# The seam between self attention and the first mixture of experts: two tanh behind the exponentials, four split products among the last batches, and the first routing in another order

**Profile.** How to read it: one execution, slowest core, us unless ns; L and a number is a source line. 1 busy time by engine, 2 the same in 40 slices (tenths; PEclk the granted TensorE clock), 3 DMA queues, 4 the chain that set the end, 5 groups by cost and what they waited for, 6 DMA issues and landing times.

```text
span 514.6 us, 10941 instructions
## 1 busy us (share of the span) xinstructions
PE 460.7 (90%) x3689; PEld 344.3 (67%) x3714; DVE 376.9 (73%) x958; ACT 273.3 (53%) x521; POOL 320.6 (62%) x525
## 2 busy tenths in 40 slices
PE   5778888999998699899999989998989997979995
PEld 4665566666775487587667866686858775756673
DVE  5458777899987569968856777777857887567763
ACT  2224566777784575475475446444663456433552
POOL 6895889889778385546735574546644763364553
PEclk9888799999998899999999999999999999898998
DMA  6520000040101000020000000000000000000000
GB/s 168 131 70 2 1 2 3 3 115 3 54 3 55 1 0 1 1 52 0 2 1 0 2 1 1 0 0 0 0 1 1 1 2 20 2 0 22 0 23 20
DMA packets 19338, 9.81 MB, mean 19 GB/s; under 512 B 6519, under 2 KB 18776, under 8 KB 19288
## 3 DMA queue, kind: packets, MB, share of 16 engines
q1 hardware_dynamic: 17848, 8.84, 6.4%
q10 hardware_dynamic: 1440, 0.33, 0.3%
HBM read 8.12 MB, written 1.05 MB: 18 GB/s over the span
## 4 chain that ended last, share of the span: by engine, by line
PE 49%; DVE 20%; POOL 14%; issue 10%; ACT 4%; DMA 1%; POOLq 0%; DVEq 0%; another core or an unknown queue 0%; ACTq 0%
PE PS L1823 9%; PE PS L1825 8%; PE PS L1824 7%; DVE work L1362 4%; POOL HLO L614 4%; PE PS L1672 3%; PE PS L1678 3%; DVE work L1367 2%; PE PS L1667 2%; PE PS L1640 2%; POOL grstd L631 2%; PE PS L1712 2%; PE PS L1722 1%; PE PS L1878 1%; PE PS L1655 1%
## 5 line engine op out<-in xcount | busy, mean ns | idle before, releaser
L614 POOL TENSOR_TENSOR HLO<-work,HHI 128x512 fp32r<-128x512 f32 x112 | 145.0, 1297 | 134.9 <-ACT HHI L859 130.1
L866 ACT ACTIVATE work<-PS 128x512 f32<-128x512 f32 x112 | 66.9, 598 | 93.8 <-PE PS L1825 89.8
L1362 DVE TENSOR_TENSOR work<-work,PS 128x512 f32<-128x512 f32 x104 | 71.0, 683 | 49.8 <-ACT work L866 19.4
L859 ACT ACTIVATE HHI<-work 128x512 fp32r<-128x512 f32 x111 | 69.8, 629 | 43.1 <-DVE work L1367 43.0
L1367 DVE TENSOR_TENSOR work<-PS,work 128x512 f32<-128x512 f32 x112 | 77.2, 691 | 13.6 <-POOL HLO L614 5.8
L1079 DVE TENSOR_REDUCE nmax<-PS 128x4 f32<-128x512 f32 x64 | 42.3, 684 | 8.3 <-PE PS L1640 7.9
L727 ACT ACTIVATE EX<-PS 128x512 f32<-128x512 f32 x64 | 34.8, 602 | 13.2 <-PE PS L1655 13.0
L1823 PE MATMUL PS<-HHI,W0H_down 128*128 128x512 f32 x72 | 35.0, 486 | 1.6 <-DVE work L1362 1.4
L1823 PE MATMUL PS<-H2H,W0H_gate 128*128 128x512 f32 (+1 forms) x72 | 31.9, 444 | 0.7 <-ACT work L866 0.7
L1823 PE MATMUL PS<-H2H,W0H_up 128*128 128x512 f32 (+1 forms) x72 | 29.5, 410 | 2.9 <-DVE work L1367 2.9
L1824 PE MATMUL PS<-HLO,W0H_down 128*128 128x512 f32 x72 | 28.5, 396 | 0.0
(11 more groups left out here) (359 smaller groups left out, 1202.6 us busy)
## 6 DMA issues: line engine op xcount, KB each, us to landing
X<-in_x_dram SPq DMA_DIRECT2D x4, 256.0 KB, 7.1
raw<-in_L_ffn_e_gate_dram SPq DMA_DIRECT2D x1, 1024.0 KB, 5.6
raw<-in_L_ffn_e_up_dram SPq DMA_DIRECT2D x1, 1024.0 KB, 7.8
out_dram<-X SPq DMA_DIRECT2D x4, 256.0 KB, 2.3
ctx_nat<-in_ctx_dram SPq DMA_DIRECT2D x2, 308.0 KB
raw<-in_L_ffn_We_gate_dram SPq DMA_DIRECT2D x1, 512.0 KB, 4.0
raw<-in_L_ffn_We_up_dram SPq DMA_DIRECT2D x1, 512.0 KB, 3.9
raw<-in_L_ffn_We_down_dram SPq DMA_DIRECT2D x1, 512.0 KB, 4.2
```

The lines of the kernel that those rows point to most:

```text
L614: pool.tensor_tensor(HLO[t][:], HH[k % 2][:], HHI[t][:].bitcast(F32), ALU.subtract).then_inc(m_sem["lo"], 1)
L859: act.activation(HHI[turn_of(m, g, k)][:], HH[k % 2][:], ACT.Copy).then_inc(S["hi"], 1)
L866: act.activation(SG[c % 2][:], PS[:, c % 2, :], ACT.Silu).then_inc(S["silu"], 1)
L1362: dve.tensor_tensor(SG[c % 2][:], SG[c % 2][:], PS[:, 4, :], ALU.mult).then_inc(S["scaled"], 1)
```

**Old kernel.**

| | before |
|---|---|
| median of 3 runs | 514.7 us (513.88 to 521.57) |
| profiled execution, its own time | 516.37 us |
| its span in the trace | 514.6 us |
| TensorE busy in matmuls | 460.7 us, 90% |
| VectorE busy | 376.9 us, 73% |
| GpSimd busy | 320.6 us, 62% |
| ScalarE busy | 273.3 us, 53% |
| mean granted TensorE clock | 0.968 |
| chain that ended last, by engine | TensorE 49%, VectorE 20%, GpSimd 14%, issue 10%, ScalarE 4% |

**Computes.**

```python
h = rmsnorm(X, norm1_w)
q = (h @ wq).reshape(B, S, N_HEADS, D_HEAD)
k = (h @ wk).reshape(B, S, N_HEADS, D_HEAD)
v = (h @ wv).reshape(B, S, N_HEADS, D_HEAD)
scores = jnp.einsum('bshd,bthd->bhst', q, k) * scale
attn = jax.nn.softmax(scores, axis=-1)
ctx = jnp.einsum('bhst,bthd->bshd', attn, v).reshape(B, S, d)
X = X + ctx @ wo
h2 = rmsnorm(X, norm2_w).reshape(B * S, d)
logits = h2 @ router_w
probs = jax.nn.softmax(logits, axis=-1)
topw, topi = jax.lax.top_k(probs, TOP_K)
topw = jax.nn.softmax(topw, axis=-1)
combine = jnp.sum(jax.nn.one_hot(topi, N_EXPERTS, dtype=h2.dtype) * topw[..., None], axis=1)
shared = swiglu(h2, sh_gate, sh_up, sh_down)
gate = jnp.einsum('td,edf->etf', h2, e_gate)
up = jnp.einsum('td,edf->etf', h2, e_up)
eout = jnp.einsum('etf,efd->etd', jax.nn.silu(gate) * up, e_down)
spec = jnp.einsum('etd,te->td', eout, combine)
moe_out = (shared + spec).reshape(B, S, d)
```

**Patch.** On ScalarE, the first group's two tanh move from between the exponentials of batches 14 and 15 to behind the work of their slots. On TensorE, the gate products of chunks 0 and 1 (`first_gate`) and their up products (`first_up`) move out of the chunk loop into the slots of the last batches, and with them the transposes of group 1's tokens and of the first routing weights. On VectorE, the last batch's normalisation (`context`) now stands behind the first group's weights in pieces. On GpSimd, the inverse root of the last group's token scales becomes a step of its own at chunk 1, and the update of X waits for the first group's logits less their maximum. The steps of the second routing get other chunk numbers on all four engines. The arithmetic is the same.

```diff
--- before.py
+++ after.py
@@ -573,7 +573,9 @@
...
                 step(pool.tensor_tensor(a_, a_, c_, ALU.add))
-                inverse_root(rstd[:, at], a_, b_)
+
+            def root_of_token_scales(lo, n):
+                inverse_root(rstd[:, lo:lo + n], p_a[:, 0:n], p_b[:, 0:n])
                 pool.sem_inc(r_sem[0]["scale"], 1)
...
@@ -591,7 +593,9 @@
...
             token_scales(GB, 2 * GB)
+            root_of_token_scales(GB, 2 * GB)
             low_tokens(0, 0)
+            pool.wait_ge(r_sem[0]["e1"], 2)
             for b in range(0, 2 * GB, 2):
...
@@ -650,7 +654,8 @@
...

-            mixtures(pool, chunks, by_chunk((1, lambda: low_tokens(0, 1)), (2, lambda: low_tokens(0, 2)), (4, lambda: low_tokens(0, 3))), {}, matching)
+            mixtures(pool, chunks, by_chunk((1, lambda: root_of_token_scales(3 * GB, GB)), (3, lambda: low_tokens(0, 1)), (6, lambda: low_tokens(0, 2)),
+                                            (8, lambda: low_tokens(0, 3))), {}, matching)
             rest(1, G, G * NCH[1] + OFF[1][0], -1)
...
@@ -804,10 +809,6 @@
...
                     exp(of(0), 1)
-                if of(1) == B - 1:
-                    tangents(0)
-                if of(0) == B - 1:
-                    tangent_of_two(0)
                 if of(4) is not None:
...
@@ -825,8 +826,11 @@
...
                     turned_tokens(0, 0)
+                if of(1) == B - 1:
+                    tangents(0)
                 if of(0) == B - 1:
                     scaled_tokens(1)
+                    tangent_of_two(0)
                     scaled_tokens(2)
...
@@ -922,9 +926,9 @@
...

-            mixtures(act, chunks, by_chunk(*turns(0, turn), (0, lambda: turned_weights(0, 4, 0, GB)),
-                                           (0, lambda: turned_tokens(0, 1)), (1, lambda: turned_tokens(0, 2)), (2, lambda: scaled_tokens(3)),
-                                           (3, lambda: turned_tokens(0, 3)), (6, lambda: tangents(1)), (11, lambda: tangent_of_two(1)),
+            mixtures(act, chunks, by_chunk(*turns(0, turn), (0, lambda: turned_tokens(0, 1)),
+                                           (0, lambda: turned_weights(0, 4, 0, GB)), (1, lambda: turned_tokens(0, 2)), (3, lambda: scaled_tokens(3)),
+                                           (5, lambda: turned_tokens(0, 3)), (8, lambda: tangents(1)), (11, lambda: tangent_of_two(1)),
                                            (15, lambda: turned_weights(1, 5, GB, 2 * GB)), (16, lambda: turned_weights(2, 5, 3 * GB, GB))),
...
@@ -1235,16 +1239,16 @@
...
                     values_apart(of(5))
+                if of(1) == B - 1:
+                    weights_in_place(0)
+                    weights_in_pieces(0)
+                    lower_pieces(0)
                 if of(1) is not None:
...
                     row_maximum(of(3), 3)
-                if of(1) == B - 1:
-                    weights_in_place(0)
-                    weights_in_pieces(0)
-                    lower_pieces(0)
                 if of(1) is not None:
...
@@ -1505,8 +1509,8 @@
...
             mixtures(dve, chunks, by_chunk(*turns(0, turn, 9), (2, lambda: logits_of_group(1)), (3, lambda: logits_of_group(2)),
-                                           (5, lambda: logits_of_group(3)), (5, lambda: less_largest(1)), (6, lambda: indices(GB, 10)),
-                                           (7, lambda: places(1, 10, B)), (9, lambda: difference_of_two(1)), (10, lambda: difference_summed(1)),
+                                           (5, lambda: indices(GB, 10)), (7, lambda: logits_of_group(3)), (7, lambda: less_largest(1)),
+                                           (8, lambda: places(1, 10, B)), (9, lambda: difference_of_two(1)), (10, lambda: difference_summed(1)),
                                            (12, lambda: weights_in_place(1)), (13, lambda: weights_in_pieces(1)), (14, lambda: lower_pieces(1))),
...
@@ -1744,14 +1748,43 @@
...

+            S = m_sem
+            H2_0 = H2H[:, 0:GT], H2L[:, 0:GT]
+
+            def split_product(bank, high, low, x_high, x_low, start=True, stop=True):
+
+                pe.matmul(PS[:, bank, :], high, x_high, start=start, stop=False)
+                pe.matmul(PS[:, bank, :], high, x_low, start=False, stop=False)
+                return pe.matmul(PS[:, bank, :], low, x_high, start=False, stop=stop)
+
+            def first_gate(c):
+
+                pe.wait_ge(r_sem[0]["low"], 2)
+                pe.wait_ge(halved, 1)
+                pe.wait_ge(b_sem["max"], 4 * B - 1 + c)
+                split_product(c, W0H[0][:, c, :], W0L[0][:, c, :], *H2_0).then_inc(S["g"], 1)
+
+            def first_up(c):
+
+                pe.wait_ge(halved, 2)
+                pe.wait_ge(b_sem["exp"], 4 * B - 1 + c)
+                split_product(2 + c, W0H[1][:, c, :], W0L[1][:, c, :], *H2_0).then_inc(S["u"], 1)
+
             def slot(of):
...
                     scores_t(of(1), 2)
+                if of(1) == B - 1:
+                    scores_t(of(1), 3)
+                if of(0) == B - 1:
+                    turn_tokens(0, 1)
+                    turn_weights(0, 4, 0, GB)
                 if of(0) is not None:
                     project_out(of(0))
-                if of(1) is not None:
+                if of(1) == B - 1:
+                    first_gate(1)
+                elif of(1) is not None:
                     scores_t(of(1), 3)
...
@@ -1775,9 +1808,14 @@
...
                         denominators(of(1), j)
+                if of(1) == B - 1:
+                    first_up(0)
+                    first_up(1)
                 if of(2) is not None:
...
                     scores_t(of(2), 1)
+                if of(2) == B - 1:
+                    first_gate(0)
                 if of(4) is not None:
...
@@ -1812,17 +1850,7 @@
...

-            pe.wait_ge(b_sem["max"], 4 * B)
-            pe.wait_ge(r_sem[0]["low"], 2)
             pe.wait_ge(halved, 3)
-
-            S = m_sem
-
-            def split_product(bank, high, low, x_high, x_low, start=True, stop=True):
-
-                pe.matmul(PS[:, bank, :], high, x_high, start=start, stop=False)
-                pe.matmul(PS[:, bank, :], high, x_low, start=False, stop=False)
-                return pe.matmul(PS[:, bank, :], low, x_high, start=False, stop=stop)

...
@@ -1864,12 +1892,10 @@
...
                         pe.wait_ge(S["silu"], base + c)
-                    split_product(c % 2, WH[m][0][:, c, :], WL[m][0][:, c, :], xh, xl).then_inc(S["g"], 1)
-                    if not (start and c < 2):
+                        split_product(c % 2, WH[m][0][:, c, :], WL[m][0][:, c, :], xh, xl).then_inc(S["g"], 1)
                         pe.wait_ge(S["hid"], base + c)
-                    split_product(2 + c % 2, WH[m][1][:, c, :], WL[m][1][:, c, :], xh, xl).then_inc(S["u"], 1)
+                        split_product(2 + c % 2, WH[m][1][:, c, :], WL[m][1][:, c, :], xh, xl).then_inc(S["u"], 1)
                     if start and c == 0:
-                        turn_weights(0, 4, 0, GB)
                         pe.wait_ge(consts, 3)
...
@@ -1973,8 +1999,8 @@
...
             pe.wait_ge(wqv_in, 16)
-            mixtures(pe, chunks, by_chunk((0, lambda: turn_tokens(0, 1)), (1, lambda: turn_tokens(0, 2)), (1, lambda: logits(0, 1)),
-                                          (2, lambda: logits(0, 2)), (3, lambda: turn_tokens(0, 3)), (4, lambda: logits(0, 3)), *turns(0, turn),
+            mixtures(pe, chunks, by_chunk((1, lambda: logits(0, 1)), (1, lambda: turn_tokens(0, 2)),
+                                          (2, lambda: logits(0, 2)), (4, lambda: turn_tokens(0, 3)), (6, lambda: logits(0, 3)), *turns(0, turn),
                                           (15, lambda: turn_weights(1, 5, GB, 2 * GB)), (16, lambda: turn_weights(2, 5, 3 * GB, GB))),
...
```

**Predicted.** No engine is full where the change acts; the path runs from engine to engine, with VectorE nearly full at 200 us. Waits 5.6, less 1.5, plus 0.7 and 1.5, give 6.3; less 0.6, 5.7: 509.0 us, range 504.8 to 513.2.

**Effect.** New time over old: 0.9891, so faster.

The changed kernel takes 509.35 us in the median of 10 runs (507.59 to 511.60) against 514.5 us for the kernel before on the same chip. The ratio is 0.9891, with a 95% interval of 0.9861 to 0.9921: faster by 1.1%. The ratios here leave out one slow run, of the ten with the tanh put back, and are not quotients of the medians.

What follows compares the result with a forecast made beforehand.

Steps and rivals of the forecast that it cites:

- The waits in front of the tanh: ScalarE, batches 14 and 15: ready exponentials wait 3.20 and 2.41 us behind two tanh; removing this gains 5.6 us.
- 0.7 us of clock: TensorE before the first scaling: fewer gaps, so the clock falls less and the 32 denominator products return some 0.7 us.
- The give-back: VectorE: reciprocals still queue behind the first routing, the last also behind the weights in pieces; about 1.5 us comes back.
- The four early split products in the gaps: TensorE: they fill gaps and leave one chunk less to do just after the seam; about 1.5 us gained.
- 0.6 us taken off behind the first scaling: After the first scaling, VectorE nearly full at 200 to 210 us: 0.6 us lost to second-routing steps that fall badly.
- The way to the other side: In-order lists: last batch, last group's scales and second routing come late; all 5.7 us and 2 more lost, about 517 us.

**Why the prediction was right.**

The kernel became 1.1% faster because two tanh on ScalarE no longer stand in front of exponentials whose scores are ready. Moved alone, they took the kernel to 0.9891 of its time (0.9841 to 0.9942), as the whole change did (0.9891, 0.9861 to 0.9921). Put back in the changed kernel, they took it to 516.55 us against 515.65 us, 0.9989 (0.9956 to 1.0022): nothing was left.

The prediction was 509.0 us and the measured median 509.35 us. It forecast that the first chunk's scaling on VectorE comes 6.3 us earlier and that 0.6 us of this is lost behind it. Counted from the first router product on TensorE in one profiled execution each, the first scaling came 5.66 us earlier (15.08 against 20.74 us), the second 6.49 us (16.41 against 22.90 us), and the last piece of the second layer's weights 5.22 us (71.81 against 77.03 us). The terms, measured at that last piece where nothing else is said:

- The waits in front of the tanh, 3.20 and 2.41 us, less 1.5 us that VectorE's queue gives back, plus 0.7 us of clock: 4.8 us forecast. With the tanh moved alone the distance fell by 4.96 us, and the granted clock was 1.00 from 160 to 180 us, where it had been 0.83. The give-back is real: in the changed kernel the chain from 163 to 175 us runs over VectorE's first routing and its reciprocals. That the sum came so near is in part luck. The prediction counts the denominators of one batch, 1.75 us against 1.01 us; those of the batch ahead of it stood on that kernel's chain too, at 1.71 us (the line below), so the clock gave back about 1.4 us. The give-back is then about 2.1 us, an estimate (3.20 + 2.41 + 1.4 - 4.96): two terms were too small, and they cancel. The Trainium skill states in "PSUM — Partial Sum Buffer", section "Engine vs sequencer instructions", that the queues of ScalarE, VectorE and GpSimd are strictly first in, first out. The trace agrees, with 3.20 us of ScalarE idle while exponentials with ready scores stood behind the first tanh.

```profile
164.67 1.71 PE PS L1672 x32
```

- The four early split products in the gaps: 1.5 us forecast. At the second scaling the changed kernel was 1.36 us ahead of the kernel with the tanh moved alone (16.41 against 17.77 us), at the last piece only 0.26 us (71.81 against 72.07 us). This is the term that was mis-sized: most of the lead was lost behind the seam. In the changed kernel TensorE is busy 0.90 us of the 2.60 us from 172.7 to 175.3 us, its clock is at half (1.2 GHz) from about 175.6 to 179.3 us, and the products of the third chunk take 0.43 us a piece on the chain that ended last, instead of 0.23 (lines below). With ten idle transposes in that gap the clock stayed at 1.00 and the distance fell to 70.98 us. So the rest of the change is worth 1.09 us at the full clock, and the fall of the clock took 0.83 us of it back. The other 0.27 us of the lead went between the second scaling and the last piece, and no run shows to what.

```profile
177.46 0.43 PE PS L1756
...
181.08 0.23 PE PS L1757
```

- The forecast that the clock falls less was right for the moved tanh and wrong for what was put on top: the fall came later, and met matmuls on the path. The Trainium skill says in "TensorE: Matmul & The Clock Gate", section "What's actually happening", that the throttled clock is the default and activity releases it; the filled gap agrees, 1.00 against 0.83 over 170 to 180 us. Not every such gap brings a fall: with the tanh moved alone TensorE was busy 1.21 of the 3.00 us from 164 to 167 us, and the clock stayed at 1.00.
- 0.6 us taken off behind the first scaling, for routing steps that fall badly: the lead shrank by 0.44 us there (5.66 to 5.22 us), but the routing is not seen as the cause. With the second routing and GpSimd's steps in the old order the kernel took 0.9889 of the time before, and the distance was 0.33 us longer. The prediction has no term for GpSimd's later update of X. In that run, which takes it back, the first scaling came 1.02 us later.
- The way to the other side, in which the early products and the weights in pieces hold up the last batch, did not happen. Half of it is real: with the early products alone put back in the loop the changed kernel took 515.14 us, 0.9968 of the time before, because the first gate products then stood behind an output projection that waits for the weights in pieces. Without the early products that order costs 4.51 us (76.32 against 71.81 us); with them no run shows a cost.

How the remaining 0.26 us splits among the early products, the transposes and the order on VectorE and GpSimd stays open; no run moved these alone. Each distance comes from one profiled execution, and the mean granted clock of the changed kernel's runs lies between 0.964 and 0.980, so the 0.83 us is one pair's. In that pair the two kernels agree to 0.01 us up to the second scaling, and the difference begins with the products at half clock.

**What to carry to other kernels.**

When an in-order engine serves a pipeline and also a side calculation, look for the side step whose input comes late and which has ready work behind it: the waits in front of such a step are the gain that can be had by putting it behind that work, less what the producer's queue keeps. Reordering several engines at once makes the parts depend on each other: here all that was added to the moved tanh is worth 0.3 us, and taking the early products alone away again costs 4.5 us, since the other steps' order now relies on them. Before work is moved out of a stretch, see in the trace whether the clock falls behind the hole that it leaves, and which matmuls that slows.

**What the hardware showed that was not expected.**

A small VectorE operation on the path takes three to four times as long beside some operations of GpSimd. In the changed kernel the subtraction of the first group's largest logit took 1.10 us on 128x32 elements, while GpSimd subtracted on 128x512; the same line on 128x96 elements took 0.26 us later. The rows are from the timelines of GpSimd and VectorE:

```profile
163.46 1.28 POOL L585 TENSOR_TENSOR H2L<-XGT,H2H 128x512 fp32r<-128x512 f32 x1 [0.18 <-POOL rstd L421]
...
163.68 1.10 DVE L1170 TENSOR_TENSOR PR<-LG,top 128x32 f32<-128x32 f32 x1
...
194.76 0.26 DVE L1170 TENSOR_TENSOR PR<-LG,top 128x96 f32<-128x96 f32 x1
```

It ends 0.04 us after GpSimd's operation does. One operation on one shape shows it with the neighbour and without. With the second routing and GpSimd's steps put back, `combt<-iota_e,topf` started beside GpSimd's update of X, took 0.61 us and ended 0.05 us after it. In the changed kernel, where that update started 0.10 us behind it, it took 0.19 us. First that run, then the changed kernel:

```profile
164.60 0.77 POOL L589 TENSOR_TENSOR X<-X,E3T 128x256 f32<-128x256 f32 x1
164.81 0.61 DVE L1182 TENSOR_TENSOR combt<-iota_e,topf 128x32 f32<-128x32 f32 x1
```

```profile
164.97 0.93 POOL L590 TENSOR_SCALAR E3T<-Z,tg 128x256 f32<-128x256 f32 x1 [0.23 <-DVE PR L1171]
165.65 0.19 DVE L1187 TENSOR_TENSOR comb<-iota_e,topf 128x32 f32<-128x32 f32 x1
165.88 0.19 DVE L1187 TENSOR_TENSOR combt<-iota_e,topf 128x32 f32<-128x32 f32 x1
165.98 0.74 POOL L591 TENSOR_TENSOR X<-X,E3T 128x256 f32<-128x256 f32 x1
```

The Trainium skill has a rule for it in "SBUF — State Buffer", section "Who interferes with whom": a VectorE instruction with two inputs in SBUF contends with a GpSimd instruction that reads SBUF. The trace agrees for the 1.10 and the 0.61 us. It does not agree for `comb<-iota_e,topf`, which took 0.19 us although GpSimd's `E3T<-Z,tg`, an operation that reads SBUF too, ran beside it.
